# Three products of the input rows in the first node stage; the later node stage turns a group ahead, GpSimd's adds two groups behind its gathers

## The chip, the cores and the metric

The kernel runs on one NeuronCore of a Trainium2 chip. The metric is the device time of one execution in microseconds, the median of the runs taken. TensorE multiplies into PSUM, VectorE and ScalarE do elementwise work, GpSimd adds and issues the gathers, SyncE (SP) and ScalarE issue most of the other transfers. Each engine works off its own instructions in order; semaphores hold them together.

## The reference

A graph network on 50000 nodes with 50000 edges (src, dst; sorted by dst) has four blocks, each `x = x + block(relu(layernorm(x)))`. The change lies in the first:

```
h    = relu(layernorm(x))                                  # 50000 x 128, float32
m    = concat(h[dst], h[src], edge_attr @ W_ee + b_ee) @ W_pre + b_pre
mean, mx, mn, std = mean, maximum, minimum, deviation of m over the edges into each node
agg  = concat(mean, mx, mn, std)
out  = concat(h, agg, agg * s1, agg * s2) @ W_post + b_post   # s1, s2: a number per node from its edge count
x    = x + out @ W_lin + b_lin
```

The part `h[dst] @ W_pre[0:128]` is the same for all edges into a node, so the kernel adds it to mean, maximum and minimum after the reduction, masked for nodes without an edge. `W_post @ W_lin` is multiplied once, in the setup, to `w_self` (the part for h) and `w_agg`. The other blocks are an attention block, a normalised graph convolution and three plain sums over neighbours.

## The kernel before

Rows are worked on in 98 groups of 512 (four tiles k of 128 rows, one row per partition and tile). The helper `pipeline(eng, (delay, stage), ...)` writes an engine's loop: in step t each stage handles group t - delay, in the order written; `unrolled` does the same without a loop. `ready`, `freed`, `passed`, `landed` and `drained` are waits: for this group, for two groups before (a double buffer is free), for one group before, for a load, for a store. Order and waits are written out by hand; there is no planner.

The program is a row of stages with a barrier between them. Two matter here.

The first node stage (lines 660 to 760, about 80 to 536 us of the trace) normalises x. Per group SP loads x; VectorE makes moments, the norm's scales, the copy `ht` of the turned rows and eight one-hot tiles (L706, L707) for a count of edges; ScalarE makes the root, four relus `h` (L425), stores h to the table h0_tab, copies the product b out of PSUM (L725) and stores it; TensorE adds the counts, turns h (L435) and multiplies by w_b (L748). GpSimd has nothing to do. The product banks `pb` are double.

The later node stage (lines 1123 to 1311, about 1300 to 2877 us, tile names n_) finishes the first block. Per group GpSimd gathers 4 x 128 rows of 2 KB (L447) and adds c_post to x (`add_bias`, L1157, which waits for `mix` of two groups before). SP loads x and h0. TensorE turns h0, multiplies it by w_a (L1189), turns the four parts of agg through two PSUM banks (`turn_agg`), and in `project` multiplies for each tile four parts by w_agg (L1213, 384 columns) and h0 by w_self (L1216). TensorE's order in step t is turn_agg(t-1), front(t), project(t-1). VectorE's `aggregates` (L1232 to L1248) has nine operations of 128x512, `mix` twelve of 128x128 and the moments. ScalarE makes `std`, copies the turned parts (L1298), makes the norm and issues the stores. VectorE's `mix` waits for the whole of `project` and `project` for the whole of the `mix` before it.

## Time and profile before

| | |
|---|---|
| three runs | 7186.77, 7202.41, 7208.36 us, median 7202.41 |
| the profiled execution | 7186.24 us, span 7184.5 us |
| granted TensorE clock over the span | 0.837 of 2.4 GHz |
| TensorE matmuls busy | 5143.1 us, 72% |
| VectorE busy | 4640.0 us, 65% |
| ScalarE busy | 2856.3 us, 40% |
| GpSimd busy | 3874.2 us, 54% |
| transfers | 1206.94 MB, 168 GB/s |

The busy shares are means over stages that have different limits, so a stage is read from its own windows and its own timeline. A group of rows gives start, duration, engine, line, operation and tiles; in brackets stands the idle time before an instruction and what ended it.

### The profile page before, as it was taken

The page shows a single profiled execution, that of the slowest core. Times are in us where ns is not written, and L with a number is a line of the kernel's source. Part 1 is how long each engine was busy: PE and PEld are TensorE (multiplying, and loading weights), DVE is VectorE, ACT ScalarE, POOL GpSimd, SP SyncE. Part 2 cuts the span into 40 slices and gives each one's busy share as a digit, 9 for nine tenths or more (in the row PEclk, how much of TensorE's full clock was granted, in tenths as well). Part 3 has the DMA queues.
Part 4 walks back from the last instruction along what each step waited for, and adds up shares of the span by engine and source line. Part 5 has one row for each costly group of instructions (what it writes and reads, how often), then busy time and mean ns, then how long its engine had stood idle before and what let it go on. Part 6 is the DMA issues. An engine that isn't in the chain of part 4 may idle for free. (4 is left out here: it accounts for less than half of the span.)

```text
span 7184.5 us, 112197 instructions
## 1 busy us (share of the span) xinstructions
PE 5143.1 (72%) x26059; PEld 3871.1 (54%) x26060; DVE 4640.0 (65%) x13261; ACT 2856.3 (40%) x6284; POOL 3874.2 (54%) x3845
## 2 busy tenths in 40 slices
PE   4653888899999998888577677776566367466466
PEld 2442666566666666555455544444465356355455
DVE  5985777566666666333699788886289236146269
ACT  2552656333333333444466555554122123122122
POOL 0003666333333332777566577775774577676776
PEclk8886888899999999899798888888577568578578
DMA  4554666443443433344455566666488369379379
GB/s 162 172 166 72 204 202 203 157 136 129 135 134 129 138 131 109 117 120 124 122 175 174 174 205 200 204 204 187 120 235 228 99 190 288 112 205 285 105 208 262
DMA packets 1206410, 1206.94 MB, mean 168 GB/s; under 512 B 227820, under 2 KB 910596, under 8 KB 1205985
## 3 DMA queue, kind: packets, MB, share of 16 engines
q1 hardware_dynamic: 846624, 493.13, 24.5%
q0 software_dynamic: 144512, 337.01, 17.7%
q10 hardware_dynamic: 215040, 374.17, 13.9%
q8 instruction: 89, 1.46, 0.1%
q14 instruction: 145, 1.18, 0.1%
HBM read 647.14 MB, written 559.12 MB: 168 GB/s over the span
## 5 line engine op out<-in xcount | busy, mean ns | idle before, releaser
L1912 PE MATMUL p_acc<-p_ring,p_hot 128*128 x6272 | 1285.5, 376 | 866.9 <-ACT p_hot L1898 783.5
L1912 PEld LDWEIGHTS p_acc<-p_ring,p_hot 128*128 128x128 f32 x6272 | 1153.0, 263 | 1000.1 <-issue 988.6
L1882 POOL DMA_INDIRECT p_ring<-z_tab,r_src_i x1176 | 1123.8, 956 | 516.4 <-issue 336.4
L1898 ACT CAST p_hot<-m_s 128x512 f32<-128x512 uint8 x784 | 481.5, 618 | 1677.2 <-POOLq L1888 1466.7
L1213 PE MATMUL n_py<-r_w_agg,n_aggt 128*128 128x384 f32 x3136 | 1077.7, 487 | 1.1 <-DVE n_x L1268 1.1
L1213 PEld LDWEIGHTS n_py<-r_w_agg,n_aggt 128*128 128x128 f32 x3136 | 567.4, 191 | 312.7 <-ACT n_aggt L1298 1.3
L1157 POOL TENSOR_TENSOR n_xc<-n_x,r_c_post 128x512 f32<-128x512 f32 x98 | 125.1, 1277 | 896.7 <-DVE n_x L1256 896.6
L425 ACT ACTIVATE n_h<-n_x,n_ln_shift,n_ln_scale 128x128 f32<-128x128 f32 x1176 | 484.1, 482 | 220.5 <-DVE n_ln_shift L418 220.5
L447 POOL DMA_INDIRECT e_rows<-b_tab,r_src_i x392 | 424.5, 1083 | 244.0 <-issue 137.7
L1359 POOL DMA_INDIRECT dn_tab<-m_dlog,r_first_i x392 | 421.6, 1076 | 177.3 <-issue 114.2
L447 POOL DMA_INDIRECT e_rows<-m_tab,r_src_i x392 | 374.6, 956 | 249.9 <-ACT e_scaled L1584 124.7
L447 POOL DMA_INDIRECT n_agg<-e_tab,r_last_i x392 | 397.2, 1013 | 140.0 <-issue 128.2
L2095 DVE TENSOR_TENSOR p_z<-p_acc,r_hop_b 128x512 f32<-128x512 f32 x196 | 135.1, 689 | 493.8 <-PE p_acc L1912 484.7
L1882 POOL DMA_INDIRECT p_ring<-t_tab,r_src_i x392 | 373.9, 954 | 146.8 <-issue 122.1
L447 POOL DMA_INDIRECT n_sums<-e_tab,r_last_i x392 | 378.2, 965 | 134.3 <-issue 93.7
L1256 DVE SCALAR_TENSOR_TENSOR n_x<-n_py,r_nsc,n_xc 128x128 f32<-128x128 f32 x392 | 110.4, 344 | 466.5 <-PE n_py L1216 466.5
L1567 DVE TENSOR_TENSOR_SCAN e_run<-r_keep,e_run,e_pt 128x512 f32<-128x512 f32 (+1 forms) x294 | 354.8, 1263 | 11.9 <-PE e_pt L435 11.4
L1298 ACT COPY n_aggt<-n_pq 128x512 f32<-128x512 f32 x392 | 210.9, 588 | 360.8 <-PE n_pq L435 360.8
L435 PE MATMUL n_pt<-r_ident,n_h 128*128 128x128 f32 x1176 | 186.4, 282 | 182.5 <-ACT n_h L425 160.8
L1626 PE MATMUL e_pr<-r_ident,e_run 128*128 128x128 f32 x1176 | 187.8, 311 | 170.2 <-ACT e_res L1594 170.2
L878 POOL IOTA mp_step_no<- 98x8 f32 x1 | 0.1, 137 | 568.9 <-POOLq L162 568.9
L399 DVE BATCH_NORM_STATS2 n_ln_stats<-n_x 128x6 f32<-128x128 f32 x1176 | 256.2, 281 | 34.2 <-DMA n_x<-in_x 25.1
(308 smaller groups left out, 11324.0 us busy)
## 6 DMA issues: line engine op xcount, KB each, us to landing
e_tab<-e_res ACTq DMA_DIRECT2D x98, 1024.0 KB
e_tab<-e_res ACTq DMA_DIRECT2D x98, 776.0 KB
z_tab<-p_z SPq DMA_DIRECT2D x294, 256.0 KB
h_tab<-n_h ACTq DMA_DIRECT2D x196, 256.0 KB, 3.6
n_h<-h_tab SPq DMA_DIRECT2D x196, 256.0 KB
y_tab<-p_total SPq DMA_DIRECT2D x196, 256.0 KB
p_y<-y_tab SPq DMA_DIRECT2D x196, 256.0 KB
n_x<-in_x SPq DMA_DIRECT2D x194, 256.0 KB
```

The lines of the kernel that those rows point to most:

```text
L399: ins = v.bn_stats(self.stats[:, u, k, :], self.src(u)[:, k, :])
L425: ins = act.activation(self.dst(u)[:, k, :], self.src(u)[:, k, :], ACT.Relu, scale=self.scale[:, u, k:k + 1], bias=self.shift[:, u, k:k + 1])
L435: ins = pe.transpose(dst[:, k * P:(k + 1) * P], src[:, k, :], ident[:, :])
L447: pool.indirect_dma_start(out=dst[:, k, :], out_offset=None, in_=table[:, :], in_offset=bass.IndirectOffsetOnAxis(ap=index[:, t:t + 1], ax ...
L1213: pe.matmul(py[k][:, :], aggt[:, q, k * P:(k + 1) * P], w_agg[:, q, :, :].rearrange("p j n -> p (j n)"), start=(q == 0), stop=False, skip_ ...
L1298: act.copy(aggt[:, q, :], pq[q % 2][:, :]).then_inc(q_taken, 1)
L1359: pool.indirect_dma_start(out=dn_tab[:, :], in_=dlog[:, u, k, :], in_offset=None, out_offset=bass.IndirectOffsetOnAxis(ap=first_i[:, t:t + ...
L1567: v.tensor_tensor_scan(t[:, u, :], m[0:n], p[:, :], t[:, 1 - u, ROWS - 1:ROWS], ALU.mult, ALU.add).then_inc(scanned[j], 1)
L1626: ins = pe.transpose(pr[j][:, k * P:(k + 1) * P], run[j][:, u, k * P:(k + 1) * P], ident[:, :])
L1882: pool.indirect_dma_start(out=self.ring[:, slot * D:(slot + 1) * D], out_offset=None, in_=self.table[:, :], in_offset=bass.IndirectOffsetO ...
L1898: act.copy(self.hot[:, t % TPG, :], s8[:, t, :]).then_inc(self.hot_there, 1)
L1912: ins = pe.matmul(self.acc[:, bass.ds(node * D, D)], self.hot[:, t % TPG, k * P:(k + 1) * P], self.ring[:, bass.ds(at[s] * D, D)], start=F ...
```

## The change

- First node stage: one matmul per tile of 384 columns with w_in makes b, the product with w_a and the product with w_self. They lie in four PSUM banks that are one buffer, no longer two. ScalarE copies all three at once. GpSimd adds c_pre to the second and c_post to the third, and SP stores these two to own_tab, four groups behind its loads. h is no longer stored. The two iotas for the one-hots are 16-bit integers instead of float32.
- Later node stage: SP loads the two from own_tab (512 KB a group) instead of h0. TensorE's turning of h0 and its two products are gone. `turn_agg` has four PSUM banks and runs in step t for group t, a group ahead of `project`; `aggt` is double. `mix` is two groups behind `aggregates` and works in two halves, each with its own wait for its half of `project`, which waits for `mix` by halves. The norm is three groups behind. GpSimd's add takes the loaded product in c_post's place and is two groups behind the gathers.

```diff
-    h0_tab = dram("h0_tab", (NPAD, D))
+    own_tab = dram("own_tab", (GROUPS, P, 2 * ROWS))
...
+    def own_rows_of(g):
+        return own_tab[g] if isinstance(g, int) else own_tab[bass.ds(g, 1)].rearrange("o p w -> (o p) w")
...
-    iota_p = S.sb("iota_p", [P, P])
-    iota_q = S.sb("iota_q", [P, TILES])
+    iota_p = S.sb("iota_p", [P, P], U16)
+    iota_q = S.sb("iota_q", [P, TILES], U16)
...
-    ps = [S.ps(f"ps{i}", [P, 512]) for i in range(6)]
+    banks = S.ps("banks", [P, 6 * 512])
+    ps = [banks[:, i * 512:(i + 1) * 512] for i in range(6)]
...
-        v.tensor_copy(w_self[:, :], ps[0][:, 0:D])
+        v.tensor_copy(w_in[:, 2, :], ps[0][:, 0:D])
...
-    count, pt, pb = ps[0], ps[1:3], ps[3:5]
...
-        "turned", "ht_there", "prod", "b_there", "hot", "used"))
+    parts = N0.sb("parts", [P, 2, 3, TPG, D])
+    count, prods = ps[0], banks[:, 2 * 512:6 * 512].rearrange("p (k w) -> p k w", w=512)
+    pt = [ps[1], N0.ps("pt1", [P, 512])]
...
+        def store_own(g, u, r):
+            ready(sp, biased, g)
+            sp.dma_start(own_rows_of(g), parts[:, u, 1:3].rearrange("p q k d -> p (q k d)"))\
+                .then_inc(own_out[u], 16)
+        pipeline(sp, (0, load), (4, store_own))
...
+    @block.gpsimd
+    def _(pool):
+        def add_biases(g, u, r):
+            ready(pool, b_there, g)
+            pool.tensor_tensor(parts[:, u, 1], parts[:, u, 1], row_bc(c_pre[:, :]), ALU.add)
+            pool.tensor_tensor(parts[:, u, 2], parts[:, u, 2], row_bc(c_post[:, :]), ALU.add)\
+                .then_inc(biased, 1)
+        pipeline(pool, add_biases)
...
             ln.root_of(act, g, u)
         def relu(g, u, r):
-            drained(act, h_out, u, r)
             freed(act, turned, g)
             ln.relu_of(act, g, u)
         def take_b(g, u, r):
             ready(act, prod, g)
             drained(act, b_out, u, r)
-            act.copy(flat(b[:, u]), pb[u][:, :]).then_inc(b_there, 1)
-        def store_h(g, u, r):
-            ready(act, ln.done, g)
-            act.dma_start(rows_of(h0_tab, g), h[:, u, :, :]).then_inc(h_out[u], 16)
+            drained(act, own_out, u, r)
+            act.copy(parts[:, u].rearrange("p q k d -> p k q d"),
+                     prods[:, :, 0:3 * D].rearrange("p k (q d) -> p k q d", d=D)).then_inc(b_there, 1)
         def store_b(g, u, r):
             ready(act, b_there, g)
-            act.dma_start(rows_of(b0_tab, g), b[:, u, :, :]).then_inc(b_out[u], 16)
-        pipeline(act, (1, relu), (1, store_h), (3, take_b), (3, store_b), (0, root))
+            act.dma_start(rows_of(b0_tab, g), parts[:, u, 0]).then_inc(b_out[u], 16)
+        pipeline(act, (1, relu), (3, take_b), (3, store_b), (0, root))
...
+            passed(pe, b_there, g)
             for k in range(TPG):
-                ins = pe.matmul(pb[u][:, k * D:(k + 1) * D], ht[:, u, k * P:(k + 1) * P], w_b[:, :],
-                                start=True, stop=True)
+                ins = pe.matmul(prods[:, k, 0:3 * D], ht[:, u, k * P:(k + 1) * P],
+                                w_in[:, :, :].rearrange("p q n -> p (q n)"), start=True, stop=True)
             ins.then_inc(prod, 1)
...
-    aggt = S.sb("aggt", [P, 4, ROWS])
+    aggt = S.sb("aggt", [P, 2, 4, ROWS])
...
-    pq = [S.ps(f"pq{i}", [P, ROWS]) for i in range(2)]
+    pq = [S.ps(f"pq{i}", [P, ROWS]) for i in range(4)]
...
-        def add_bias(g, u, r):
+        def add_own(g, u, r):
             landed(pool, x_in, u, r)
             pool.sem_inc(sent, 1)
-            freed(pool, mix1, g)
+            landed(pool, own_in, u, r)
             pool.sem_inc(sent, 1)
-            pool.tensor_tensor(xc[:, u], x[:, u], row_bc(c_post[:, :]), ALU.add).then_inc(xc_there, 1)
-        unrolled(gather, add_bias)
+            freed(pool, mix1, g, 2)
+            pool.sem_inc(sent, 1)
+            pool.tensor_tensor(xc[:, u], x[:, u], own[:, u, 1], ALU.add).then_inc(xc_there, 1)
+        unrolled((0, gather), (2, add_own))
...
-            freed(sp, turned, g)
-            sp.dma_start(h0[:, u, :, :], rows_of(h0_tab, g)).then_inc(h_in[u], 16)
+            freed(sp, a_masked, g)
+            sp.dma_start(own[:, u].rearrange("p q k d -> p (q k d)"), own_rows_of(g)).then_inc(own_in[u], 16)
...
         def turn_agg(g, u, r):
             for q in range(4):
                 if q == 0:
                     ready(pe, shifted, g)
                 if q == 3:
                     ready(pe, std_there, g)
-                if q < 2:
-                    if not (isinstance(g, int) and g == 0):
-                        pe.wait_ge(q_taken, g * 4 - 1 + q)
-                else:
-                    pe.wait_ge(q_taken, g * 4 + q - 1)
-                turn(pe, pq[q % 2], agg[:, u, :, q * D:(q + 1) * D], q_turned)
+                if not (isinstance(g, int) and g == 0):
+                    pe.wait_ge(q_taken, g * 4 - 3 + q)
+                turn(pe, pq[q], agg[:, u, :, q * D:(q + 1) * D], q_turned)
         def project(g, u, r):
             ready(pe, q_taken, g, 4)
             for k in range(TPG):
-                if k == 0:
-                    passed(pe, x1_there, g)
+                if k % 2 == 0 and not (isinstance(g, int) and g == 0):
+                    pe.wait_ge(x1_there, g * 2 - 1 + k // 2)
                 for q in range(4):
-                    pe.matmul(py[k][:, :], aggt[:, q, k * P:(k + 1) * P],
-                              w_agg[:, q, :, :].rearrange("p j n -> p (j n)"), start=(q == 0), stop=False,
-                              skip_group_check=True)
-                ins = pe.matmul(py[k][:, 0:D], h0t[:, u, k * P:(k + 1) * P], w_self[:, :],
-                                start=False, stop=True, skip_group_check=True)
-            ins.then_inc(prod, 1)
-        def front(g, u, r):
-            turn_h0(g, u, r)
-            times_a(g, u, r)
-        pipeline(pe, (1, turn_agg), (0, front), (1, project))
+                    ins = pe.matmul(py[k][:, :], aggt[:, u, q, k * P:(k + 1) * P],
+                                    w_agg[:, q, :, :].rearrange("p j n -> p (j n)"), start=(q == 0),
+                                    stop=(q == 3))
+                if k % 2 == 1:
+                    ins.then_inc(prod, 1)
+        pipeline(pe, (0, turn_agg), (1, project))
...
         def aggregates(g, u, r):
             A = agg[:, u]
-            ready(v, a_prod, g)
+            landed(v, own_in, u, r)
             passed(v, shifted, g)
-            v.tensor_tensor(am[:, :, :], pa[:, :].rearrange("p (k d) -> p k d", k=TPG), row_bc(c_pre[:, :]),
-                            ALU.add).then_inc(a_biased, 1)
+            v.tensor_tensor(am[:, :, :], own[:, u, 0], scalars(g, S_HAS), ALU.mult).then_inc(a_masked, 1)
             landed(v, got, u, r, 16 * TPG)
             v.tensor_tensor(mean[:, :, :], A[:, :, 0:D], scalars(g, S_INV), ALU.mult).then_inc(means, 1)
+            passed(v, var_there, g)
             v.tensor_tensor(sq[:, :, :], A[:, :, D:2 * D], scalars(g, S_INV), ALU.mult).then_inc(sqs, 1)
-            ready(v, a_biased, g)
-            v.tensor_tensor(am[:, :, :], am[:, :, :], scalars(g, S_HAS), ALU.mult).then_inc(a_masked, 1)
             ready(v, means, g)
             freed(v, std_there, g)
...
         def mix(g, u, r):
-            ready(v, prod, g)
             ready(v, xc_there, g)
             drained(v, x_out, u, r)
             freed(v, ln.done, g)
-            for k in range(TPG):
-                ins = v.scalar_tensor_tensor(out=x1[:, u, k, :], in0=py[k][:, D:2 * D],
-                                             scalar=scalar_of(g, S_LOG, k), in1=xc[:, u, k, :],
...
-            ready(v, x1_there, g)
+            for half in range(2):
+                ks = (2 * half, 2 * half + 1)
+                v.wait_ge(prod, g * 2 + (half + 1))
+                for k in ks:
+                    ins = v.scalar_tensor_tensor(out=x1[:, u, k, :], in0=py[k][:, D:2 * D],
+                                                 scalar=scalar_of(g, S_LOG, k), in1=xc[:, u, k, :],
+                                                 op0=ALU.mult, op1=ALU.add)
+                ins.then_inc(mix1, 1)
+                v.wait_ge(mix1, g * 2 + (half + 1))
+                for k in ks:
+                    ins = v.scalar_tensor_tensor(out=x1[:, u, k, :], in0=py[k][:, 2 * D:3 * D],
+                                                 scalar=scalar_of(g, S_ALOG, k), in1=x1[:, u, k, :],
+                                                 op0=ALU.mult, op1=ALU.add)
+                ins.then_inc(mix2, 1)
+                v.wait_ge(mix2, g * 2 + (half + 1))
+                for k in ks:
+                    ins = v.tensor_tensor(x1[:, u, k, :], x1[:, u, k, :], py[k][:, 0:D], ALU.add)
+                ins.then_inc(x1_there, 1)
+            ready(v, x1_there, g, 2)
             ln.moments_of(v, g, u)
         def scales(g, u, r):
             ln.scale_of(v, g, u)
-        pipeline(v, (2, scales), (0, aggregates), (1, mix))
+        pipeline(v, (3, scales), (0, aggregates), (2, mix))
...
@@ -1294,8 +1283,8 @@
             for q in range(4):
                 act.wait_ge(q_turned, g * 4 + q + 1)
                 if q == 0:
-                    passed(act, prod, g)
-                act.copy(aggt[:, q, :], pq[q % 2][:, :]).then_inc(q_taken, 1)
+                    freed(act, prod, g, 2)
+                act.copy(aggt[:, u, q, :], pq[q][:, :]).then_inc(q_taken, 1)
...
-        pipeline(act, (1, take_agg), (0, take_h0t), (2, norm), (2, store), (0, std))
+        pipeline(act, (3, norm), (3, store), (0, std), (0, take_agg))
...
```

## Rows read from the trace of the kernel before

**Rows 1.** Windows, columns: stretch, us, PE, PEld, DVE, ACT, POOL busy, PEclk, DMA share, GB/s.
```profile
400.00:530.00 130.00, 79.95 (x463) 56.12 (x462) 119.15 (x534) 72.96 (x173) 0.00 (x0) 0.89 0.53 170
...
645.00:1290.00 645.00, 552.90 (x2825) 421.37 (x2825) 465.58 (x390) 381.45 (x777) 418.75 (x386) 0.81 0.61 198
...
1800.00:2000.00 200.00, 188.18 (x859) 127.23 (x857) 128.54 (x384) 74.39 (x152) 65.65 (x62) 1.00 0.41 133
```

**Rows 2.** Waits in the later node stage, 1330 to 2860 us.
```profile
DVE n_x L1256 <- PE n_py L1216: 457.1, 97, 6.8
```

**Rows 3.** Timeline of the later node stage, TensorE: start us, us, engine, line, operation.
```profile
2003.22 2.24 PEld L1213 LDWEIGHTS n_py<-r_w_agg,n_aggt 128*128 128x128 f32 x8
...
2006.14 2.75 PE L1213 MATMUL n_py<-r_w_agg,n_aggt 128*128 128x384 f32 x8
...
2008.72 0.39 PE L1216 MATMUL n_py<-r_w_self,n_h0t 128*128 128x128 f32 x2
...
2015.82 0.91 PEld L435 LDWEIGHTS n_pq<-r_ident,n_agg 128*128 128x128 f32 x8 [0.47 <-ACT n_aggt L1298]
...
2019.02 2.24 PEld L1213 LDWEIGHTS n_py<-r_w_agg,n_aggt 128*128 128x128 f32 x8
```

**Rows 4.** Timeline of the same stage, VectorE and GpSimd.
```profile
2001.98 0.95 POOL L447 DMA_INDIRECT n_agg<-e_tab,r_last_i  x1 [0.17 <-issue]
...
2005.75 1.29 POOL L447 DMA_INDIRECT n_agg<-e_tab,r_last_i  x1 [0.30 <-issue]
...
2015.07 1.12 DVE L1256 SCALAR_TENSOR_TENSOR n_x<-n_py,r_nsc,n_xc 128x128 f32<-128x128 f32 x4 [4.64 <-PE n_py L1216]
...
2016.34 1.13 DVE L1262 SCALAR_TENSOR_TENSOR n_x<-n_py,r_nsc,n_x 128x128 f32<-128x128 f32 x4
...
2018.41 0.87 DVE L399 BATCH_NORM_STATS2 n_ln_stats<-n_x 128x6 f32<-128x128 f32 x4
...
2021.20 0.68 DVE L1235 TENSOR_TENSOR n_mean<-n_agg,r_nsc 128x512 f32<-128x512 f32 x1
...
2025.41 0.69 DVE L1248 TENSOR_TENSOR n_var<-n_sq,n_var 128x512 f32<-128x512 f32 x1
```

**Rows 5.** First node stage: one line's durations (ns min/median/max, first and last start), then timeline.
```profile
L700 DVE COPY n_ht<-s_ps x98: 683/691/693, 88.0 to 529.6; 128x512 f32<-128x512 f32 x98
...
301.30 0.58 ACT L725 COPY n_b<-s_ps 128x512 f32<-128x512 f32 x1 [0.66 <-ACT n_h L425]
...
302.56 0.30 ACT L411 ACTIVATE n_ln_std<-n_ln_mv,r_eps 128x4 f32<-128x4 f32 x1 [0.68 <-ACT n_b L725]
...
303.64 1.65 ACT L425 ACTIVATE n_h<-n_x,n_ln_shift,n_ln_scale 128x128 f32<-128x128 f32 x4 [0.78 <-DVE n_ln_shift L418]
...
305.40 0.25 DVE L706 TENSOR_SCALAR s_hot_p<-s_iota_p,s_p_col 128x128 bf16<-128x128 f32 x1
```

**Rows 6.** Durations of three lines: one-hots, and a copy in the edge stage.
```profile
L706 DVE TENSOR_SCALAR s_hot_p<-s_iota_p,s_p_col x392: 252/281/289, 81.9 to 526.2; 128x128 bf16<-128x128 f32 x196
...
L707 DVE TENSOR_SCALAR s_hot_q<-s_iota_q,s_q_col x392: 415/419/426, 82.1 to 526.4; 128x392 bf16<-128x392 f32 x196
...
L1071 ACT COPY e_ea_t<-e_pe_t x98: 244/246/258, 640.2 to 1282.5; 40x128 f32<-40x128 f32 x98
```

**Rows 7.** GpSimd's adds and VectorE beside them: timeline at two places, durations of two lines.
```profile
1311.70 2.15 DVE L1244 TENSOR_TENSOR n_agg<-n_agg,n_am 128x512 f32<-128x512 f32 x1
...
1312.02 1.27 POOL L1157 TENSOR_TENSOR n_xc<-n_x,r_c_post 128x512 f32<-128x512 f32 x1
...
4501.94 1.26 POOL L1690 TENSOR_TENSOR n_x2c<-n_x,r_c_gcn 128x512 f32<-128x512 f32 x1
...
4502.13 1.10 DVE L1711 TENSOR_SCALAR n_wsum<-n_sums 128x12 f32<-128x12 f32 x1
...
L1711 DVE TENSOR_SCALAR n_wsum<-n_sums x98: 138/886/1277, 4097.0 to 4972.7; 128x12 f32<-128x12 f32 x98
...
L1262 DVE SCALAR_TENSOR_TENSOR n_x<-n_py,r_nsc,n_x x392: 341/343/354, 1336.7 to 2868.7; 128x128 f32<-128x128 f32 x196
```

More of the change, by code:

```diff
@@ L367, in build @@
         nsc = R.sb("nsc", [P, GROUPS, NSC, TPG])
-        w_a, w_b = R.sb("w_a", [P, D]), R.sb("w_b", [P, D])
+        w_in = R.sb("w_in", [P, 3, D])
         w_edge = R.sb("w_edge", [TPG * ED, TPG, D])
         w_agg = R.sb("w_agg", [P, 4, 3, D])
-        w_self = R.sb("w_self", [P, D])
         w_m1, w_m2, w_m3 = (R.sb(f"w_m{i}", [P, D]) for i in (1, 2, 3))
@@ L664, in build @@
                 ht = N0.sb("ht", [P, 2, ROWS])
-                b = N0.sb("b", [P, 2, TPG, D])
-                count, pt, pb = ps[0], ps[1:3], ps[3:5]
-                x_in, h_out, b_out = N0.pair("x_in"), N0.pair("h_out"), N0.pair("b_out")
-                turned, ht_there, prod, b_there, hot, used = (N0.sem(n) for n in (
-                    "turned", "ht_there", "prod", "b_there", "hot", "used"))
+                parts = N0.sb("parts", [P, 2, 3, TPG, D])
+                count, prods = ps[0], banks[:, 2 * 512:6 * 512].rearrange("p (k w) -> p k w", w=512)
+                pt = [ps[1], N0.ps("pt1", [P, 512])]
+                x_in, b_out, own_out = N0.pair("x_in"), N0.pair("b_out"), N0.pair("own_out")
+                turned, ht_there, prod, b_there, biased, hot, used = (N0.sem(n) for n in (
+                    "turned", "ht_there", "prod", "b_there", "biased", "hot", "used"))
                 ln = Norm(N0, lambda u: x[:, u], lambda u: h[:, u])
@@ L682, in load @@
                                 sp.dma_start(x[:, u, :, :], t).then_inc(x_in[u], 16)
-                        pipeline(sp, load)
-                        end_of(sp, h_out)
-                        end_of(sp, b_out)
+                        def store_own(g, u, r):
[3 more added lines that the diff above has]
+                        pipeline(sp, (0, load), (4, store_own))
+                        end_of(sp, b_out)
+                        end_of(sp, own_out)
+                    @block.gpsimd
[6 more added lines that the diff above has]
+                        pipeline(pool, add_biases)
                     @block.vector
@@ L1124, in build @@
             S = Scope(nc, c2, "n1")
-            x, h0 = S.sb("x", [P, 2, TPG, D]), S.sb("h0", [P, 2, TPG, D])
+            x, own = S.sb("x", [P, 2, TPG, D]), S.sb("own", [P, 2, 2, TPG, D])
             xc = S.sb("xc", [P, 2, TPG, D])
-            h0t = S.sb("h0t", [P, 2, ROWS])
             agg = S.sb("agg", [P, 2, TPG, 4 * D])
@@ L1179, in _ @@
                 def _(pe):
-                    def turn_h0(g, u, r):
-                        landed(pe, h_in, u, r)
-                        passed(pe, h0t_there, g)
-                        turn(pe, pt, h0[:, u], turned)
-                    def times_a(g, u, r):
-                        ready(pe, h0t_there, g)
-                        passed(pe, a_biased, g)
-                        for k in range(TPG):
-                            ins = pe.matmul(pa[:, k * D:(k + 1) * D], h0t[:, u, k * P:(k + 1) * P], w_a[:, :],
-                                            start=True, stop=True)
-                        ins.then_inc(a_prod, 1)
                     def turn_agg(g, u, r):
@@ L1254, in mix @@
                         freed(v, ln.done, g)
-                        for k in range(TPG):
-                            ins = v.scalar_tensor_tensor(out=x1[:, u, k, :], in0=py[k][:, D:2 * D],
-                                                         scalar=scalar_of(g, S_LOG, k), in1=xc[:, u, k, :],
-                                                         op0=ALU.mult, op1=ALU.add)
-                        ins.then_inc(mix1, 1)
-                        ready(v, mix1, g)
-                        for k in range(TPG):
-                            ins = v.scalar_tensor_tensor(out=x1[:, u, k, :], in0=py[k][:, 2 * D:3 * D],
-                                                         scalar=scalar_of(g, S_ALOG, k), in1=x1[:, u, k, :],
-                                                         op0=ALU.mult, op1=ALU.add)
@@ L1265, in mix @@
-                        ins.then_inc(mix2, 1)
-                        ready(v, mix2, g)
-                        for k in range(TPG):
-                            ins = v.tensor_tensor(x1[:, u, k, :], x1[:, u, k, :], py[k][:, 0:D], ALU.add)
-                        ins.then_inc(x1_there, 1)
-                        ready(v, x1_there, g)
+                        for half in range(2):
[16 more added lines that the diff above has]
+                            ins.then_inc(x1_there, 1)
@@ L1274, in scales @@
                         ln.scale_of(v, g, u)
-                    pipeline(v, (2, scales), (0, aggregates), (1, mix))
+                    pipeline(v, (3, scales), (0, aggregates), (2, mix))
                 @block.scalar
                 def _(act):
-                    def take_h0t(g, u, r):
-                        ready(act, turned, g)
-                        freed(act, prod, g)
-                        act.copy(h0t[:, u, :], pt[:, :]).then_inc(h0t_there, 1)
                     def std(g, u, r):
@@ L1305, in store @@
                     def store(g, u, r):
-                        ready(act, x1_there, g)
+                        ready(act, x1_there, g, 2)
                         act.dma_start(rows_of(x1_tab, g), x1[:, u, :, :]).then_inc(x_out[u], 16)
```

19 lines of the change are left out of this document (8 added, 11 removed).

## The prediction

> **What bounds the kernel now.** I read the windows by stage first, then the waits of the two stages the diff touches, then their timelines. The chain of waits is of no use here: it names only the last stage. In the later node stage (tile names n_, lines 1123 to 1311) TensorE's matmuls are busy 188 of 200 us at a granted clock of 1.00, the full 2.4 GHz [rows 1]. VectorE waits there for `project`, 457.1 us in 97 waits [rows 2]: TensorE sets this stage. One group takes 15.80 us (`project` starts at 2003.22 and again at 2019.02) [rows 3], and it runs from the first gather at 1300.7 to about 2877.
>
> The first node stage takes (529.6 - 88.0)/97 = 4.55 us per group [rows 5]. No single engine is far ahead there: ScalarE's in-order loop (copy, root, relus, copy) closes in the same 4.6 us as VectorE's.
>
> **The change, TensorE in the later stage.** For one tile k the eight records of w_agg (four q, two each) go from 2006.14 to 2008.72, 2.58 us; 4 x 2.58 = 10.3 us. Eight transposes of `agg` load in 0.91 us from 2015.82; sixteen cost 1.8. What stands between 2016.73 and 2019.02 (turning h0, the wait for ScalarE's copy, times w_a) is 2.3 us and goes; so do the 0.48 us wait ahead of q2, since there are four banks now, and the self product, about 0.22 us x 4 [rows 3]. TensorE needs 10.3 + 1.8 = 12.1 us per group. `project` is a group behind the turns, so neither copies nor ScalarE's square root stand in its way: with `project` starting at 0 and ending at 10.3, VectorE's shifts for the next turns are ready near 7 to 8.5 and the root near 10.5, for use at 11.7.
>
> **VectorE in the later stage is late next.** Mix, four by four, runs from 2015.07 to 2018.41, 3.34 us. In halves there are three more breaks between dependent blocks of 0.15 us (2015.07 + 1.12 against 2016.34): 3.8 us. Moments, scales with the wait for the root, and one add take 2.79 us (2018.41 to 2021.20). That add (L1232) goes, as c_pre is already in `own`, 0.6 us; the eight other operations of `aggregates` start 0.6 us apart (2021.20 to 2025.41, plus 0.69), 4.9 us [rows 4]. Sum: 3.8 + 2.8 - 0.6 + 4.9 = 10.9 us.
>
> To this GpSimd's add comes. In the fill of the stage the add of 1.27 us began at 1312.02 inside VectorE's L1244 (two SBUF inputs), and L1244 took 2.15 instead of 0.69 us: it stood still. In the last node stage L1711, a tensor_scalar over 12 elements, started at 4502.13 inside the add of 4501.94 and ended with it; over 98 groups it has a minimum of 138 and a median of 886 ns [rows 7]. VectorE operations that read PSUM on one side ran beside these adds without loss (L1262 at most 354 ns), and there lies the add now. After the change the add no longer waits for `mix`: the next gathers start when the turns end, four issues 1.26 us apart (2001.98 to 2005.75) [rows 4] take 5.1 us, and the add follows at 5.1 to 6.5, when VectorE is in its masks and shifts, all with two SBUF inputs. I charge 2.15 - 0.69 = 1.5 us: 12.4 us per group for VectorE, against 12.1 for TensorE. Taken: 12.4; lower end 12.1 (the stall hidden in VectorE's slack), upper end 13.0 (the longer handshakes exposed by half a microsecond). Gain: 97 x (15.80 - 12.4) = 330 us. Fill and drain differ by 2 us at most, as the mix of the last group has half its work done.
>
> GpSimd itself (5.1 + 1.3 us), ScalarE (about 6.3 us) and the DMA queues stay under 12. Traffic rises by 0.25 MB a group, to about 2.36 MB in 12.4 us, 190 GB/s against 133 now; the edge stage moves 198 [rows 1]. `own` is loaded after the add of two groups before, over 8 us ahead of its use. SP waits for nothing new there.
>
> **The first stage pays.** Count from the end of ScalarE's copy. Its root starts 0.68 us later (301.88 to 302.56, the DMA issue of b in between), the relus at 1.76 after the end (303.64), and last 1.65 [rows 5]. The issue of h0 goes, 0.6 us. The copy grows from 512 to 1536 columns: 40x128 costs 246 ns and 128x512 585, which makes 0.88 ns a column and 1.49 us; the ends are 0.585 (no growth) and three copies, 1.76 [rows 5, 6]. Without anything else ScalarE's loop would close in 0.7 + 0.3 + 0.6 + 1.65 + 0.05 + 1.49 = 4.8 us. TensorE multiplies 384 columns where it had 128: eight records of 0.32 us, 2.6 us, into one set of banks, so product and copy alternate: 2.6 + 1.5 + 0.2 = 4.3 us at 2.4 GHz, hidden in 4.8. Without that cover, at 1.2 GHz, it would be 5.2 + 1.5 + 0.2 = 6.9; the granted clock of 0.89 there [rows 1] mixes the two levels, and with more matmuls than now I expect no less.
>
> But GpSimd now has two adds per group, 2.5 us back to back, beginning 0.2 us after the copy's end. VectorE's shift (two SBUF inputs) and its one-hots (tensor_scalar, as L1711) can't pass them. Shift would run at 1.3, so it slips in between the adds at 1.4 or waits until 2.7. One-hots start 1.76 us after the relus start (303.64 to 305.40), and the next adds start 1.65 + 0.05 + 1.49 + 0.2 = 3.4 after them. That leaves 1.65 us for four pairs. A pair now takes about 0.53 us (0.28 and 0.42 with overlap), of which some 0.27 grows with columns, by the slope between 128 and 392 columns [rows 6]. How fast a 16-bit iota is, no row here tells; bounds are 0.53 (nothing gained) and 0.26 (only the fixed part). I take the middle, 0.39: four pairs are 1.6 us, and the last of them reaches the adds. It ends after the first or second add, then reciprocal, shift (late again), relus start at 2.95 to 3.4, and the period is that + 1.65 + 0.05 + 1.49 = 6.15 to 6.6. With 0.53 a pair 0.5 us remain behind the adds: 7.0. If the one-hots just clear the adds and shift slips in between: 4.9. Taken: 6.3. Loss: 97 x (6.3 - 4.55) = 170 us, and 10 us in the drain, where three products and copies alternate in the open and a 512 KB store follows two adds.
>
> The Trainium skill, VectorE: DVE Perf Modes, section on the perf-mode tier table, has tensor_scalar at four elements a cycle for 16-bit SBUF operands and two for fp32. By it the pair would be about 0.39 us, an estimate from that page; by the rows alone, with 0.53, this stage would take 7.0 and not 6.3 us per group, and the total would be some 70 us higher. No row here shows a 16-bit VectorE input.
>
> The setup's iota and copies change by under 1 us.
>
> **Sum.** Against the profiled execution's own 7186.24 us (span 7184.5): 7186 - 330 - 2 + 170 + 10 = 7034. The median of the runs shown, 7202.41, is 16 us above that execution, so I add a few microseconds: 7040.
>
> **Rivals.**
> A, the forecast: 12.4 and 6.3 us. Total 7040. Chance 0.5. For it: a VectorE operation of just this kind is stalled in more than half of 98 groups [rows 7].
> B, the adds do not hurt in the first stage: VectorE and adds fall into a rhythm apart, at 4.8 to 5.2 us per group. Total 7186 - 330 - 2 + 24 to 63 + 10 = 6890 to 6930. Chance 0.25. For it: a cycle of 4.9 us closes by my own count if the one-hots gain 0.1 us more. Against it: nothing in the queues holds them apart.
> C, the stalls are worse: one-hots at 0.53, two stalls a group in the later stage; 7.0 and 13.0 us. Total 7186 - 272 - 2 + 238 + 10 = 7160. Chance 0.14.
> D, the split doesn't pay as said: TensorE still waits a microsecond for `mix` halves or the root, 13.4 us, first stage 5.5. Total 7186 - 233 - 2 + 102 = 7053. Chance 0.05.
> E, slower: TensorE's clock falls in the later stage. The edge stage has matmuls busy 553 of 645 us and a clock of 0.81, the first node stage 0.89, against 1.00 here [rows 1]. If VectorE's stalls open gaps and the clock goes to 0.81, TensorE's 12.1 us become 14.9, the gain 87 us, and with the first stage's 180 the total is 7186 - 87 - 2 + 180 = 7277. It decides from 14.0 us per group on, a clock of 0.86. Against it: the gaps left would be smaller than today's, at a clock of 1.00. Chance 0.06.
>
> **How the numbers follow.** Likeliest is A, with its own range 6990 to 7090. The range takes in most of B and C: 6880 to 7150. A measurement of this kernel tells 0.3%, some 21 us, from no change: faster than 7181 are A, B, D and most of C, 0.92; 0.03 within; slower E and the tail of C, 0.05.
>
> **What would show it.** `project` starts every 12.1 to 12.5 us, at a clock of 1.00, and no wait of TensorE over 0.3 us. Masks and shifts (the lines after the landing of `own`) with one operation a group at 1.5 to 2.1 us where the rest have 0.69. In the first stage a copy of 128x1536 near 1.5 us; one-hots of 0.25 and 0.32, some at 1.5 or more beside an add; about 6.3 us per group. I am wrong if the first stage stays under 5.3, or if all VectorE operations keep their durations beside the adds, or if `project`'s period is over 13.

## The result, and the profile after

The changed kernel takes 6887.19 us (median of four runs, 6873.16 to 6901.63) against 7196.26 for the kernel before: a ratio of 0.9572, interval 0.9554 to 0.959. Timed once more at the end, in five runs, the ratio was 0.9569 (0.9556 to 0.9583). The profiled execution took 6899.69 us, its span is 6897.9. The forecast was 7040: right in direction, 153 us too slow, and 7 us above the lower end of the range. What came is near the price of rival B (6890 to 6930), by its cause: the adds hardly hurt in the first stage.

The windows of the changed kernel (first node stage, edge stage, later node stage), in the columns of [rows 1]:

```profile
100.00:500.00 400.00, 333.76 (x1344) 190.91 (x1344) 330.99 (x1597) 275.06 (x505) 226.73 (x168) 1.00 0.62 220
680.00:1325.00 645.00, 544.73 (x2730) 416.52 (x2729) 451.76 (x379) 370.85 (x752) 419.31 (x379) 0.80 0.62 193
1900.00:2100.00 200.00, 197.42 (x773) 124.87 (x772) 179.76 (x485) 84.04 (x177) 85.27 (x82) 1.00 0.60 190
```

In the later stage PE is busy 197.4 of 200 us where it was 188.2, and VectorE 179.8 where it was 128.5 (the time for which an operation is held counts as busy): the two are nearly level. PEclk is 1.00 in both node stages.

Durations (ns min/median/max) with first and last start of lines in the changed kernel, the first stage's copy of `ht` in its two forms and the weight loads of `project`:

```profile
L724 DVE COPY n_ht<-s_banks x49: 676/679/692, 87.8 to 543.5; 128x512 f32<-128x512 f32 x49
L724 DVE COPY n_ht<-n_pt x49: 676/678/692, 92.3 to 546.1; 128x512 f32<-128x512 f32 x49
L1212 PEld LDWEIGHTS n_py<-r_w_agg,n_aggt x3136: 190/190/337, 1371.1 to 2587.6; 128*128 128x128 f32 x196
```

Its longest wait of TensorE and of VectorE for a result, and VectorE's wait for `project`, 1400 to 2500 us (in total, times, longest):

```profile
PEld n_pq L442 <- ACT n_agg L1279: 30.6, 83, 0.6
DVE n_ln_scale L415 <- ACT n_ln_std L410: 39.7, 89, 0.5
DVE n_x L1250 <- PE n_py L1212: 1.2, 1, 1.2
```

First stage: (546.1 - 87.8)/97 = 4.72 us for a group, where it was 4.55 [rows 5]. Later stage: from 1371.1 to 2587.6 are 1216.5 us; less the 10.3 us of the last group and divided by 97 that is 12.4 us for a group, where it was 15.80. The wait of 457.1 us of [rows 2] has shrunk to a single one of 1.2: VectorE sets this stage now. TensorE's longest is 30.6 us in 83 waits, for the root of the deviation (L1279) ahead of its last turn.

Where the 286.6 us between the two spans went: the later stage gave 326 us between first and last `project`; the first stage took 26 (16.7 in its loop, the rest in its drain). The edge stage, whose code is the same, took 21.7 us more in this execution (from its first scan to its last 664.7 against 643.0). In the twelve other profiles below it took 640 to 660, and 643.0 in the second profile of the changed kernel, so I don't put those 21.7 us down to the change. Fill, drain and the stages behind account for the rest, some 8 us.

The later stage in the changed kernel, timeline of VectorE, GpSimd and TensorE:

```profile
1914.46 0.69 DVE L1228 TENSOR_TENSOR n_mean<-n_agg,r_nsc 128x512 f32<-128x512 f32 x1
1915.06 0.69 DVE L1230 TENSOR_TENSOR n_sq<-n_agg,r_nsc 128x512 f32<-128x512 f32 x1
1915.66 2.15 DVE L1233 TENSOR_TENSOR n_var<-n_mean 128x512 f32<-128x512 f32 x1
1915.97 1.28 POOL L1173 TENSOR_TENSOR n_xc<-n_x,n_own 128x512 f32<-128x512 f32 x1
1917.74 0.68 DVE L1236 TENSOR_TENSOR n_agg<-n_agg,n_am 128x512 f32<-128x512 f32 x1
...
1921.69 0.42 PEld L442 LDWEIGHTS n_pq<-r_ident,n_agg 128*128 128x128 f32 x4 [0.18 <-ACT n_agg L1279]
1922.08 9.98 PEld L1212 LDWEIGHTS n_py<-r_w_agg,n_aggt 128*128 128x128 f32 x32
```

This is the stall that was forecast: one operation with two inputs in SBUF is 2.15 us long where its neighbours have 0.69, beside an add of 1.28, as in [rows 7].

The first stage in the changed kernel, two groups. In the first, nothing is paused; in the second a one-hot is, and then the shift:

```profile
306.81 1.43 ACT L749 COPY n_parts<-s_banks 128x1536 f32<-128x1536 f32 x1
308.20 0.25 DVE L730 TENSOR_SCALAR s_hot_p<-s_iota_p,s_p_col 128x128 bf16<-128x128 uint16 x1
308.32 1.48 POOL L706 TENSOR_TENSOR n_parts<-n_parts,r_c_pre 128x512 f32<-128x512 f32 x1 [1.95 <-ACT n_parts L749]
308.37 0.32 DVE L731 TENSOR_SCALAR s_hot_q<-s_iota_q,s_q_col 128x392 bf16<-128x392 uint16 x1
308.39 2.82 PE L769 MATMUL s_banks<-r_w_in,n_ht 128*128 128x384 f32 x8 [0.74 <-ACT n_parts L749]
309.49 0.33 DVE L417 SCALAR_TENSOR_TENSOR n_ln_shift<-n_ln_mv,n_ln_scale 128x4 f32<-128x4 f32 x1
309.77 1.26 POOL L707 TENSOR_TENSOR n_parts<-n_parts,r_c_post 128x512 f32<-128x512 f32 x1
309.92 1.65 ACT L424 ACTIVATE n_h<-n_x,n_ln_shift,n_ln_scale 128x128 f32<-128x128 f32 x4 [0.67 <-DVE n_ln_shift L417]
...
340.83 1.35 DVE L730 TENSOR_SCALAR s_hot_p<-s_iota_p,s_p_col 128x128 bf16<-128x128 uint16 x1
340.87 1.27 POOL L706 TENSOR_TENSOR n_parts<-n_parts,r_c_pre 128x512 f32<-128x512 f32 x1 [1.94 <-ACT n_parts L749]
342.11 0.31 DVE L731 TENSOR_SCALAR s_hot_q<-s_iota_q,s_q_col 128x392 bf16<-128x392 uint16 x1
342.54 1.02 DVE L417 SCALAR_TENSOR_TENSOR n_ln_shift<-n_ln_mv,n_ln_scale 128x4 f32<-128x4 f32 x1
```

In the first group the last pair starts at 308.20, 0.12 us ahead of the add. Neither half of it is held; the add is instead (1.48 where 1.27 is its length undisturbed). The shift at 309.49 starts inside the first add and ends with it (0.33 us where it takes 0.16 without adds), and so goes ahead of the second. In the second group the one-hot starts 0.04 us ahead of the add and stands through all of it. Of the 98 groups 7 took over 5.5 us (5.7 to 5.8, one 7.3), 88 took 4.6 to 4.9. So the forecast's mechanism is in this kernel, in 7 groups out of 98.

Over all groups the edge between the two is sharp. In 89 groups the last pair's first one-hot starts 0.047 to 0.148 us ahead of the add, and it is never held. In 5 it starts 0.010 to 0.039 us ahead, and it is held each time, for 1.33 to 1.35 us. The two long groups besides are one whose second one-hot, 0.09 us into the add, is held, and one in which only the shift is.

### The profile page after: what moved, and what is told of

Same layout as the page of the kernel before. It is cut to its first block and busy times, and to the rows that moved or that the text cites. A ratio compares the mean times of both kernels' runs of the same rounds, so it can differ in the third digit from the quotient of the medians.

```text
span 6897.9 us, 108619 instructions
## 1 busy us (share of the span) xinstructions
PE 4994.3 (72%) x24099; PEld 3668.7 (53%) x24100; DVE 4699.7 (68%) x13163; ACT 2864.2 (42%) x6186; POOL 4131.1 (60%) x4041
## 3 DMA queue, kind: packets, MB, share of 16 engines
q8 instruction: 88, 1.44, 0.1%
## 5 line engine op out<-in xcount | busy, mean ns | idle before, releaser
L1212 PE MATMUL n_py<-r_w_agg,n_aggt 128*128 128x384 f32 x3136 | 1028.8, 487 | 0.0
L1212 PEld LDWEIGHTS n_py<-r_w_agg,n_aggt 128*128 128x128 f32 x3136 | 589.0, 190 | 390.5 <-issue 1.2
L1348 POOL DMA_INDIRECT dn_tab<-m_dlog,r_first_i x392 | 402.8, 1028 | 169.5 <-issue 117.0
L1556 DVE TENSOR_TENSOR_SCAN e_run<-r_keep,e_run,e_pt 128x512 f32<-128x512 f32 (+1 forms) x294 | 354.8, 1262 | 19.1 <-PE e_pt L442 14.3
L769 PE MATMUL s_banks<-r_w_in,n_ht 128*128 128x384 f32 x784 | 278.2, 498 | 70.3 <-ACT n_parts L749 69.6
L706 POOL TENSOR_TENSOR n_parts<-n_parts,r_c_pre 128x512 f32<-128x512 f32 x98 | 142.5, 1454 | 274.7 <-ACT n_parts L749 274.7
L442 PE MATMUL n_pt<-r_ident,n_h 128*128 128x128 f32 x980 | 157.3, 284 | 176.0 <-ACT n_h L424 164.1
L1082 DVE TENSOR_TENSOR_SCAN e_run<-r_keep,e_run,e_pt 128x512 f32<-128x512 f32 (+1 forms) x98 | 125.1, 1276 | 209.5 <-ACT e_sq L1102 182.4
L1615 PEld LDWEIGHTS e_pr<-r_ident,e_run 128*128 128x128 f32 x1176 | 148.1, 159 | 220.7 <-ACT e_res L1583 196.8
```

Source lines behind the costliest of these rows:

```text
L442: ins = pe.transpose(dst[:, k * P:(k + 1) * P], src[:, k, :], ident[:, :])
L769: ins = pe.matmul(prods[:, k, 0:3 * D], ht[:, u, k * P:(k + 1) * P], w_in[:, :, :].rearrange("p q n -> p (q n)"), start=True, stop=True)
L1212: ins = pe.matmul(py[k][:, :], aggt[:, u, q, k * P:(k + 1) * P], w_agg[:, q, :, :].rearrange("p j n -> p (j n)"), start=(q == 0), stop=(q ...
L1348: pool.indirect_dma_start(out=dn_tab[:, :], in_=dlog[:, u, k, :], in_offset=None, out_offset=bass.IndirectOffsetOnAxis(ap=first_i[:, t:t + ...
L1556: v.tensor_tensor_scan(t[:, u, :], m[0:n], p[:, :], t[:, 1 - u, ROWS - 1:ROWS], ALU.mult, ALU.add).then_inc(scanned[j], 1)
L1615: ins = pe.transpose(pr[j][:, k * P:(k + 1) * P], run[j][:, u, k * P:(k + 1) * P], ident[:, :])
```

## The experiments

Edits are to the changed kernel. A group's time in the first node stage is a median over its 98 groups unless it says mean; in the later stage it is (last - first add of GpSimd)/97, or the same between groups well inside.

**Float32 iotas.**

```diff
-            iota_p = S.sb("iota_p", [P, P], U16)
-            iota_q = S.sb("iota_q", [P, TILES], U16)
+            iota_p = S.sb("iota_p", [P, P])
+            iota_q = S.sb("iota_q", [P, TILES])
```

> The changed kernel with the two iotas of the first node stage back in float32, nothing else. Theory 1 (the run of one-hots is not paused: GpSimd's first add starts when the run lets it, and the shift slips in between the two adds): four pairs grow by .14 us each, .56 in all, and the shift comes later by that, so a group takes 5.2 us in place of 4.65 and the stage about 55 us more. Theory 2 (mine from before the result: GpSimd's add pauses whichever one-hot it meets, here a slower one that it meets in full): 6.3 to 7.0 us for a group, 160 to 230 us more. In the trace: under theory 1 the widest one-hot stays near .42 us, under theory 2 one of them in each group is 1.4 to 2.7 us.

Measured: 7022.79 us, 6.27 us for a group. Its timeline:

```profile
302.99 0.42 DVE L731 TENSOR_SCALAR s_hot_q<-s_iota_q,s_q_col 128x392 bf16<-128x392 f32 x1
303.04 1.56 POOL L706 TENSOR_TENSOR n_parts<-n_parts,r_c_pre 128x512 f32<-128x512 f32 x1 [3.16 <-ACT n_parts L749]
303.32 1.37 DVE L730 TENSOR_SCALAR s_hot_p<-s_iota_p,s_p_col 128x128 bf16<-128x128 f32 x1
304.57 1.58 POOL L707 TENSOR_TENSOR n_parts<-n_parts,r_c_post 128x512 f32<-128x512 f32 x1
305.14 1.02 DVE L417 SCALAR_TENSOR_TENSOR n_ln_shift<-n_ln_mv,n_ln_scale 128x4 f32<-128x4 f32 x1
306.26 1.65 ACT L424 ACTIVATE n_h<-n_x,n_ln_shift,n_ln_scale 128x128 f32<-128x128 f32 x4 [2.29 <-DVE n_ln_shift L417]
```

The last pair's first one-hot now starts 0.28 us after the add's start and is held until the add ends, and the shift is held by the second add. Theory 1 (the run of one-hots can't be paused) fell. It is theory 2, the mechanism of the prediction, a little under its 6.3 us. The pair ahead of the last now straddles the add's start (302.99) and runs. What stayed open is whether the type or the place decides.

**Five pairs of 16-bit one-hots**, the same place as above with the changed kernel's type:

```diff
+                                if k == TPG - 1:
+                                    v.tensor_scalar(hot_p[:, u, TPG, :], iota_p[:, :], p_col[:, t], None, ALU.is_equal)
+                                    ins = v.tensor_scalar(hot_q[:, u, TPG, :], iota_q[:, :], q_col[:, t], None, ALU.is_equal)
```

> The changed kernel with a fifth pair of one-hots made for each group of the first node stage (from the same 16-bit iotas, the last pair once more, into a slot that nothing reads), so that the run of one-hots ends .39 us later against GpSimd's first add. The run with float32 iotas came to 6.27 us for a group, with one one-hot paused (1.37 us) and the shift paused (1.02 us). Theory 3 (it is the place: an add that finds more than the last pair still to come pauses the next one-hot and then the shift, whatever the type): one of the last pair shows 1.2 us or more, the shift 1.0 us, and a group takes 5.9 to 6.2 us. Theory 1 (a run of 16-bit one-hots is not paused as long as it goes on): all one-hots stay under .33 us, the add shows 1.9 us, and a group takes 5.0 to 5.1 us.

Measured: 6983.89 us, 6.08 us for a group. Its timeline:

```profile
302.22 1.50 POOL L706 TENSOR_TENSOR n_parts<-n_parts,r_c_pre 128x512 f32<-128x512 f32 x1 [3.17 <-ACT n_parts L752]
302.25 0.32 DVE L731 TENSOR_SCALAR s_hot_q<-s_iota_q,s_q_col 128x392 bf16<-128x392 uint16 x1
302.49 1.30 DVE L733 TENSOR_SCALAR s_hot_p<-s_iota_p,s_p_col 128x128 bf16<-128x128 uint16 x1
303.69 1.44 POOL L707 TENSOR_TENSOR n_parts<-n_parts,r_c_post 128x512 f32<-128x512 f32 x1
304.13 1.02 DVE L417 SCALAR_TENSOR_TENSOR n_ln_shift<-n_ln_mv,n_ln_scale 128x4 f32<-128x4 f32 x1
```

Theory 3: the place decides. A pair costs 0.39 us of VectorE, and this one cost 1.44 us a group.

**No adds in the first stage:** the two `pool.tensor_tensor` of `add_biases` replaced by `pool.sem_inc(biased, 1)`, so that the biases are left out of the rows.

> The changed kernel without GpSimd's two adds of biases in the first node stage (the biases are left out of the rows, the waits stay). Theory 1 (the adds delay only the shift by about .1 us, and the alternation of products and copy, 4.64 us, holds the stage as much as ScalarE's loop does): 4.55 to 4.65 us for a group, 0 to 10 us less. Theory 2 (the adds are what the stage waits for): 4.2 us or less, 40 us less or more.

Measured: 6860.1 us, 4.53 us for a group (mean 4.59, no group over 5.5). The median is a poor measure here, as half the groups take 4.4 to 4.5 us and half 4.7 to 4.8. By the means, 4.72 against 4.59, the adds cost 0.14 us a group; 0.10 of it stands in the seven long groups and 0.04 in all others. That is theory 1. Without the adds copy starts follow each other by 4.58 us (301.72 to 306.30) and TensorE still waits for the copy. The shift:

```profile
304.43 0.16 DVE L417 SCALAR_TENSOR_TENSOR n_ln_shift<-n_ln_mv,n_ln_scale 128x4 f32<-128x4 f32 x1
```

**Root ahead of the copy:** `pipeline(act, (1, relu), (0, root), (3, take_b), (3, store_b))`.

> The changed kernel with ScalarE's root in the first node stage moved ahead of its copy. Theory 1 (the alternation of products and copy over the one set of banks, 1.42 + .15 + 2.82 + .25 = 4.64 us, bounds a group): no gain, 4.6 to 4.8 us for a group, within 10 us. Theory 2 (ScalarE's chain root, reciprocal, shift, relu bounds it): the .65 us in which ScalarE waits for the shift goes, 4.2 to 4.4 us for a group, 25 to 45 us less.

Measured: 6887.53 us, 4.79 us for a group: no gain, as theory 1 had it. A few groups take under 4.5, but VectorE now waits for the rows of x, 73.3 us in 83 waits between 100 and 500 us, where the changed kernel has hardly any.

**The copy in halves** (and GpSimd's add of the later stage first, as further down).

```diff
-                            ready(act, prod, g)
...
+                            for half in range(2):
...
+                                act.wait_ge(prod, g * 2 + (half + 1))
...
+                                if k == 0:
+                                    passed(pe, half_there, g)
+                                if k == 2:
+                                    passed(pe, b_there, g)
```

> The changed kernel with ScalarE's copy of the first node stage's products in two halves, so that TensorE's next products start behind the first half (each half has its own wait), and with GpSimd's add of the later stage ahead of its gathers, which gave 32 us. Theory 1 (the first stage alternates between products and copy): the products no longer wait for a whole copy, ScalarE's loop bounds a group at 4.65 to 4.75 us with the second copy's own cost of .15, so nothing is gained there alone. Theory 2 (the alternation is the only bound): 4.4 us or less. Later stage 12.07 us in both.

Measured: 6826.33 us; 4.65 us for a group in the first stage, mean 4.67: no gain there. By theory 1 ScalarE's loop alone is as long as the alternation was.

**Both together.**

> As the run with the copy in halves, and besides ScalarE's root ahead of its copy, so that neither ScalarE's wait for the shift nor the alternation is left. Theory 1 (the two bounds are tied, and both have to go): 4.2 to 4.5 us for a group in the first node stage, 15 to 40 us less than with one of them alone. Theory 2 (the load of the rows into two buffers bounds it, as the wait of .81 us for it with the root ahead alone suggests): 4.6 to 4.8 us, no gain.

Measured: 6841.18 us; 4.85 us for a group, more than either theory had. This row of its waits (100 to 500 us) is theory 2's, though no run gave the load more room:

```profile
DVE n_ln_stats L398 <- DMA n_x<-in_x: 59.3, 65, 1.6
```

**Store of b from SyncE.** `store_b` moved to `pipeline(sp, (0, load), (5, store_b), (4, store_own))`, on top of the halves.

> As the run with the copy in halves and the add of the later stage ahead of its gathers, and in the first node stage the store of the b rows is issued by SyncE (five groups back) in place of ScalarE, whose loop loses the .34 us of the issue. Theory 1 (ScalarE's loop bounds the stage): 4.3 to 4.45 us for a group in place of 4.65, 20 to 35 us less. Theory 2 (the shift then comes .35 us earlier, meets GpSimd's first add in place of slipping in between the two, and is held until that ends): the shift shows .4 us or more and a group takes 4.5 to 4.65 us, under 15 us less.

Measured: 6880.4 us; median 4.64, mean 4.93 us for a group, as 23 groups took over 5.5. Its timeline:

```profile
303.32 1.51 POOL L710 TENSOR_TENSOR n_parts<-n_parts,r_c_pre 128x512 f32<-128x512 f32 x1 [1.99 <-ACT n_parts L755]
303.83 1.02 DVE L417 SCALAR_TENSOR_TENSOR n_ln_shift<-n_ln_mv,n_ln_scale 128x4 f32<-128x4 f32 x1
304.80 1.27 POOL L711 TENSOR_TENSOR n_parts<-n_parts,r_c_post 128x512 f32<-128x512 f32 x1
```

The shift, some 0.35 us earlier, is held until the first add ends, as theory 2 had it: ScalarE's saving is gone, and more with it. That 23 groups were slow wasn't foreseen.

**The add of the later stage ahead of its gathers.**

```diff
-                    unrolled((0, gather), (2, add_own))
+                    unrolled((2, add_own), (0, gather))
```

> The changed kernel with GpSimd's add of the later node stage issued before the gathers of its step in place of behind them, so that it falls beside VectorE's operations that read PSUM. Theory 1 (the add pauses a VectorE operation with two inputs in SBUF and no other): the 2.15 us row is gone, all five such lines show .69, VectorE's part falls under TensorE's, and a group takes 12.1 us, the length of TensorE's own work, in place of 12.2 to 12.3: 10 to 25 us less. Theory 2 (the add costs VectorE its 1.46 us wherever it stands): one of the operations that read PSUM shows 1.8 us or more, and the time stays within 5 us.

Measured: 6859.23 us, 12.07 us for a group against 12.41. Timeline of this kernel, its window, and VectorE's wait for `project` (1400 to 2500 us):

```profile
1904.21 0.61 DVE L1256 SCALAR_TENSOR_TENSOR n_x<-n_py,r_nsc,n_x 128x128 f32<-128x128 f32 x2
1904.24 1.28 POOL L1173 TENSOR_TENSOR n_xc<-n_x,n_own 128x512 f32<-128x512 f32 x1 [5.57 <-DVE n_x L1250]
1904.85 0.48 DVE L1262 TENSOR_TENSOR n_x<-n_x,n_py 128x128 f32<-128x128 f32 x2
...
1908.80 0.69 DVE L1230 TENSOR_TENSOR n_sq<-n_agg,r_nsc 128x512 f32<-128x512 f32 x1
1909.40 0.69 DVE L1233 TENSOR_TENSOR n_var<-n_mean 128x512 f32<-128x512 f32 x1
```

```profile
1900.00:2100.00 200.00, 200.00 (x802) 129.21 (x801) 163.14 (x502) 89.03 (x183) 87.90 (x82) 1.00 0.58 192
```

```profile
DVE n_x L1250 <- PE n_py L1212: 91.0, 91, 1.6
```

The operations beside the add read `py` from PSUM and keep their length, the five of 128x512 have 0.68 to 0.73, and TensorE is busy 200.00 of 200 us. VectorE now waits 1.0 us a group for `project`, and TensorE's waits for the root are gone. So it is theory 1: the stall did cost time, 0.34 us a group of its 1.46, and 12.1 us is TensorE's own length.

**TensorE's and ScalarE's order put back** (`pipeline(pe, (1, turn_agg), (1, project))`, and on ScalarE `(1, take_agg), (0, std)`), the rest as changed.

> The changed kernel with the orders of TensorE and ScalarE in the later node stage as they were: a group is turned just ahead of its own products, and ScalarE copies the turned rows of the group before ahead of this one's square root. The three products stay in the first stage and GpSimd's adds two groups back. Theory 1 (TensorE has to wait after its turns for the last copy, as it has nothing else to do): 13.6 to 14.6 us for a group in place of 12.3, 120 to 220 us more. Theory 2 (all of the gain comes from the products moved away, the order is worth nothing): within 20 us.

Measured: 7307.78 us, 17.15 us for a group, slower than the kernel before: no theory had that. Waits between 1900 and 2100 us:

```profile
DVE n_am L1226 <- DMA n_own<-own_tab: 67.0, 12, 10.6
PEld n_py L1212 <- DVE n_x L1262: 48.0, 12, 7.3
```

`aggregates` wait for the load of `own`, which stands in SyncE's queue behind the load that waits for GpSimd's add (190.6 us in 12 waits of SyncE), which stands behind four gathers that wait for the turns; and the mix that frees TensorE's banks stands behind `aggregates`. With the turns late this ring, read from the waits and the code, sets the stage. Two of the four orders put back are worse than all four, as the next run shows.

**All four orders put back.** `unrolled((0, gather), (0, add_own))`, the line of TensorE above, `(2, scales), (0, aggregates), (1, mix)` and `(1, take_agg), (2, norm), (2, store), (0, std)`.

> The changed kernel with all four orders of the later node stage as they were before the change (TensorE, ScalarE, VectorE and GpSimd: turns just ahead of the own products, mix one group back, the add in the step of its gathers). The run that put back TensorE's and ScalarE's order alone took 17.15 us for a group, as its products had to wait 7.0 us for a mix that stood two groups back. What stays of the change: the three products made in the first stage, four banks for the turned rows, the mix in halves. Theory 1 (the removed products save TensorE its 2.3 + .9 us, and the wait for the last copy and the mix stays): 12.7 to 14.0 us for a group, 30 to 160 us more than the changed kernel. Theory 2 (the products' removal brings all of it, the order nothing): 12.1 to 12.4 us. Theory 3 (the order is the larger part): 14.1 us or more.

Measured: 6952.64 us, 13.28 us for a group, as theory 1 had it. In it TensorE waits 0.99 us for the last copy before each `project` and the turns start late; it is busy 185.3 of 200 us. So of the 3.4 us a group 2.5 come from the products moved away together with the banks and halves, which no run takes apart, and 0.9 from the orders.

**Timed.** The version with the add ahead of the gathers and the changed kernel, beside each other on one chip.

> The changed kernel with GpSimd's add of the later stage ahead of its gathers once more, now timed: 12.07 us for a group against 12.41 over the whole stage makes 33 us. Theory 1: its median lies 25 to 40 us under the changed kernel's timed beside it, that is 6847 to 6862 us against 6887, a ratio to the kernel before of 0.952 to 0.955. Theory 2 (part of the 33 us was the run-to-run difference of the edge stage, 643 to 665 us in the profiles with its code unchanged): under 15 us.

> The changed kernel as it is, timed beside the one with the add ahead of the gathers. All theories: 6870 to 6905 us, a ratio of 0.956 to 0.960.

Measured: 6836.65 us for the version (ratio 0.9522, interval 0.9509 to 0.9534; five of its six runs lie between 6832 and 6852 us; the sixth took 15383 us at a granted clock of 0.417, and why isn't known), 6873.74 for the changed kernel in five runs. The version is 37 us faster, theory 1; it is the best kernel here that was timed more than once.

## Why the prediction was right and wrong, by its steps

The later stage came as forecast and the first stage did not. The total stays inside the range only because the range took in rival B. By the prediction's own sign ("I am wrong if the first stage stays under 5.3") it was wrong on the first stage.

- **TensorE in the later stage, 12.1 us: right.** The version whose VectorE is not held runs at 12.07 with TensorE busy all the time. One sign missed by a little: TensorE was to have no wait over 0.3 us, and its waits for the root, which comes late behind the held operation, go up to 0.6.
- **VectorE late next, 10.9 + 1.5 = 12.4 us: right in place and size.** The stall is 2.15 - 0.69 = 1.46 us, the group 12.4 us in the mean (GpSimd's adds follow each other by 12.8 and 12.0 us in turn). Without the stall VectorE needs 12.07 less 1.0 of waiting for `project`, 11.1 us, where the forecast had 10.9. TensorE alone would need 12.07, so of the 1.46 us only 0.34 come through. Gain 326 us against 330. The chip's clock stayed at 1.00, so rival E fell.
- **First stage, "the last of them reaches the adds", 6.3 us: wrong, and the whole miss.** The loss was to be 180 us and was 26. The step rested on one comparison of two numbers, 1.65 us of room against 1.6 of one-hots, and by these the pairs just clear the adds: 4.9 us by the prediction's own sum, not 6.3. The pair is 0.39 us, as taken. The room was less than I had: the 3.4 us from the relus' start to the adds are 3.06 (the relus ahead of the copy at 306.81 start at 305.26, the add at 308.32), since the copy takes 1.43 us, starts as the relus end, and the add starts 0.08 us behind it. By that the last pair meets the add indeed. But meeting isn't being held: a one-hot that started 0.12 us ahead of the add, and the one that followed it 0.05 us into the add, both ran, and the add took the loss of 0.21 us. I had no row of a pair that straddled the start of an add, and treated "reaches" as "is held".
- **The price of a hold, 6.15 to 6.6 us: right within 0.1 us where every group is held.** Where a pair comes 0.27 to 0.28 us into the add, the group takes 6.27 (float32) or 6.08 (five pairs). The single held groups of the changed kernel take 5.83.
- **The forecast for 0.53 us a pair, 7.0: wrong, 0.7 too long.** The 0.5 us of one-hots that is left was to come behind both adds. In the run with float32 iotas one one-hot is held until the first add ends, its partner runs at the start of the second (304.61, 0.41 us), and only the shift is held once more.
- **Alternation of product and copy, 4.3 hidden in 4.8: mis-sized, both.** The products take 2.82 us and not 2.6, copy and handshakes 1.42 + 0.15 + 0.25: 4.64. ScalarE's loop closes in about 4.65. That they are tied fits the two runs in which the halves and the early root gained nothing by themselves. But both together gained nothing either, with VectorE waiting for the load of x, so what bounds the stage at 4.6 us is not shown.
- **Drain, 10 us: right** (26 less 16.7 is 9.3).
- **Rival B's chance, 0.25, was too low.** What was written against it, that nothing in the queues holds them apart, was true and didn't count: GpSimd's add and the shift hang on the same end of the copy, so they fall into the same places each time. It isn't quite B's rhythm apart: the last pair overlaps the first add in nearly every group, a few hundredths to a tenth of a us on the side on which it isn't held.

## What to carry to other kernels

Where two engines in a fixed rhythm come within 0.1 us of each other, the cost is a step and not a slope: here a one-hot 0.047 us ahead of the add ran and one 0.039 us ahead was held, at 1.2 us for its group, and 0.39 us of added VectorE work cost 1.44. Price both sides of the step and give both a real chance, unless a row shows which side it is. Place GpSimd's elementwise work beside VectorE operations that read PSUM; swapping two steps in GpSimd's queue did that for 37 us. And take orders of several engines back or forward together: here half of them was worse than none.

## What the runs showed of the hardware

- A VectorE operation that met an add of GpSimd either kept its length or stood until that add ended; the shift at 309.49, which started near the add's end, lost only 0.17 us by it. Held were: float32 tensor_tensor with two inputs in SBUF (0.69 to 2.15 us), tensor_scalar one-hots of either input type (0.25 to between 1.30 and 1.37), the shift over 4 elements (0.16 to 1.02). Not held: operations that read PSUM, the batch-norm statistics, reciprocals.
- Who goes first isn't settled by recorded starts alone. The one-hot at 308.37 started after the add's start and ran; the one at 302.49 started 0.27 us after it and was held; the tensor_tensor at 1915.66 started 0.31 us ahead of the add and was held. For the last pair's first one-hot the edge lies at the same place in all traces: in the changed kernel and eight of the runs above, those that started 0.047 us or more ahead of the add ran, and those 0.045 us or less ahead were held. In the later stage 94 of 98 groups have a held operation of 128x512 that starts 0.31 to 0.33 us ahead of the add, so the add's recorded start follows VectorE's operations there and is not free. The Trainium skill, SBUF — State Buffer, section "Who interferes with whom", says that issue order decides which of the two is blocked, for the whole instruction. The whole length agrees (1.46 us for an add of 1.28); the order by recorded starts agrees for the pair at 308.20 and does not for the row at 1915.66. What the chip takes as the start of an operation is left open.
- The 16-bit inputs brought a one-hot pair from 0.53 to 0.39 us from start to start (0.28 and 0.42 to 0.25 and 0.32), which is the estimate that the prediction worked out from the Trainium skill, VectorE: DVE Perf Modes.
